# A selective-scan, mixture-of-experts and feed-forward layer: each state's two half scans become one, under new engine orders

**Profile.** One profiled execution on the slowest core, in us unless ns is written; L12 is line 12 of the kernel. 1 busy time (PEld: TensorE's weight loads), 2 busy tenths in 40 slices (PEclk: granted clock), 3 DMA queues, 4 the chain that ended last, 5 costly groups with the idle time before them and its releaser, 6 DMA issues.

```text
span 852.7 us, 14265 instructions
## 1 busy us (share of the span) xinstructions
PE 652.5 (77%) x4267; PEld 529.3 (62%) x4322; DVE 706.2 (83%) x1458; ACT 517.1 (61%) x970; POOL 558.3 (65%) x452
## 2 busy tenths in 40 slices
...
GB/s 110 123 127 121 127 146 208 244 265 163 146 221 241 204 118 229 201 214 169 171 236 249 177 120 223 237 210 154 209 190 228 140 198 185 107 219 181 132 37 26
DMA packets 82088, 149.32 MB, mean 175 GB/s; under 512 B 9404, under 2 KB 51144, under 8 KB 81992
## 3 DMA queue, kind: packets, MB, share of 16 engines
...
...
## 4 chain that ended last, share of the span: by engine, by line
PE 32%; DVE 30%; issue 13%; POOL 12%; ACT 6%; DMA 5%; DVEq 1%; SPq 1%; another core or an unknown queue 0%; POOLq 0%; ACTq 0%
DVE state L1304 8%; DVE state L1318 7%; PE psU L767 6%; POOL prod L1350 5%; PE psT L781 5%; PE psY L637 4%; DVE psB L1299 4%; PE psD L661 3%; POOL rows_in L1371 3%; DMA xT_sb<-in_xT 2%; DMA weights<-in_w_pack 2%; DVE attn L1271 2%; PE psU L808 2%; PE psB L631 2%; PE psU L810 2%
## 5 line engine op out<-in xcount | busy, mean ns | idle before, releaser
L1350 POOL TENSOR_TENSOR prod<-state,c_wide 128x1024 f32<-128x1024 f32 x128 | 302.0, 2367 | 129.7 <-DVE state L1318 109.1
L1299 DVE TENSOR_TENSOR psB<-dx,psB 128x512 f32<-128x512 f32 x256 | 166.7, 684 | 19.3 <-PE psB L631 9.6
L631 PE MATMUL psB<-parts,sel 128*128 128x512 bf16 x202 | 94.0, 470 | 109.7 <-DVE state L1318 65.0
L893 ACT ACTIVATE decay<-delta,a_sb 128x1024 f32<-128x1024 f32 x128 | 141.4, 1141 | 50.1 <-DVE state L1318 48.8
L637 PE MATMUL psY<-ident,prod 128*128 128x128 f32 x1024 | 169.5, 323 | 2.6 <-DVE state L1318 1.5
L1318 DVE TENSOR_TENSOR_SCAN state<-decay,state,psB 128x512 f32<-128x512 f32 x128 | 163.3, 1276 | 8.7
L637 PEld LDWEIGHTS psY<-ident,prod 128*128 128x128 f32 x1024 | 152.0, 170 | 11.6 <-issue 7.9
L1304 DVE TENSOR_TENSOR_SCAN state<-decay,psB 128x512 f32<-128x512 f32 x128 | 155.2, 1213 | 0.1
L934 ACT ACTIVATE hid<-psU,weights 128x128 f32<-128x128 f32 x352 | 100.2, 370 | 50.1 <-PE psU L767 48.4
L631 PEld LDWEIGHTS psB<-parts,sel 128*128 128x128 bf16 x256 | 26.3, 103 | 160.7 <-DVE state L1318 92.7
L767 PE MATMUL psU<-yT_sorted,weights 128*128 128x128 f32 x704 | 95.8, 280 | 10.1 <-DMA weights<-in_w_pack 4.1
...
...
## 6 DMA issues: line engine op xcount, KB each, us to landing
c_wide<-c_rows SPq DMA_DIRECT2D x128, 512.0 KB, 5.0
...
```

What stands on the lines that cost most here:

```text
L631: pe.matmul(tokens(psB, c, h), sel[:, s, :], parts[:, c.n % 2, h * HALF:h * HALF + c.hw], start=True, stop=True).then_inc(b_ready, 1)
L893: nc.scalar.activation(decay[:, g % NDECAY, w], delta[:, n % 2, w], ACT.Exp, scale=a_sb[:, s:s + 1]).then_inc(decay_ready, 1)
L1299: v.tensor_tensor(tokens(psB, c, h), dx[:, n % 2, h * HALF:h * HALF + c.hw], tokens(psB, c, h), ALU.mult).then_inc(inp_ready, 1)
L1350: g_.tensor_tensor(prod[:, g % NPROD, w], state[:, g % NSTATE, w], c_wide[:, g % NC, w], ALU.mult).then_inc(prod_ready, 1)
```

**Timings so far.**

| | before |
|---|---|
| time, median of 3 runs | 859.77 us (859.2 to 875.19) |
| profiled execution: its own time, its span | 854.52 us, 852.7 us |
| DVE (VectorE) busy | 706.2 us (83%) |
| PE (TensorE) busy | 652.5 us (77%) |
| POOL (GpSimd) busy | 558.3 us (65%) |
| ACT (ScalarE) busy | 517.1 us (61%) |
| granted PE clock, mean | 0.851 of full speed |
| chain that ended last | PE 32%, DVE 30%, issue 13%, POOL 12%, ACT 6%, DMA 5% |

**Computes.**

```python
delta = softplus(x @ Wd + bd);  Bm = x @ WB + bB;  Cm = x @ WC + bC;  A = -exp(A_log)
def step(h, inps):
    x_t, d_t, B_t, C_t = inps
    bar_A = exp(minimum(d_t[:, :, None] * A, 2.0))
    bar_B = clip(d_t[:, :, None] * B_t[:, None, :], -2.0, 2.0)
    h = clip(bar_A * h + bar_B * x_t[:, :, None], -100.0, 100.0)
    y = sum(h * C_t[:, None, :], axis=-1) + x_t * D_param
    return (h, y)
# then: top-1 of 4 experts (silu, hidden 512) weighted by its probability, added, layer norm;
# x + that, layer norm; an int8-weight gated feed-forward (hidden 384), added, layer norm
```

**Change tried.** The task `scan_rest` and the semaphore `first_scanned` are gone. `scan` still multiplies the two halves of psB, each as its spread arrives, then waits for both and scans all 1024 tokens with one instruction. The spread of both halves of the next state waits for the end of the whole scan. The order lists of all engines are new; those of VectorE are shown, with part of TensorE's. The steady list of VectorE has other tasks between some of the scans and none between others.

```diff
 PE_ORDER = [
...
-    (-2, "yT_turn"), (-1, "spread", 2, 0), (-1, "spread", 2, 1), (-2, "logits"), (0, "bc"), (-1, "spread", 3, 0),
-    (-2, "rank"), (-1, "spread", 3, 1), (-1, "skip"), (-1, "add", 0), (-1, "spread", 4, 0), (-1, "spread", 4, 1),
-    (-1, "add", 1), (-1, "spread", 5, 0), (-1, "spread", 5, 1), (-1, "add", 2), (0, "b_turn"), (-1, "spread", 6, 0),
...
+    (-2, "spread", 1, 0), (-2, "spread", 1, 1), (-3, "add", 15), (-1, "z"), (-3, "yT_turn"), (-2, "spread", 2, 0),
+    (-2, "spread", 2, 1), (-3, "logits"), (-1, "bc"), (-2, "spread", 3, 0), (-2, "spread", 3, 1), (-2, "skip"),
+    (-2, "add", 0), (-3, "rank"), (-2, "spread", 4, 0), (-2, "spread", 4, 1), (-1, "b_turn"), (-2, "add", 1),
+    (-2, "spread", 5, 0), (-2, "spread", 5, 1), (-2, "spread", 6, 0), (-2, "spread", 6, 1), (-2, "add", 2),
...
 DVE_ORDER = [
-    (-4, "stats", 0, 0), (-2, "scan_rest", 4), (-4, "aggr", 0, 0), (-2, "scan", 5), (-4, "centre", 0),
-    (-4, "affine", 0), (-4, "stats", 0, 1), (-2, "scan_rest", 5), (-4, "aggr", 0, 1), (-2, "scan", 6),
-    (-2, "scan_rest", 6), (-2, "scan", 7), (-1, "delta"), (-2, "scan_rest", 7), (-4, "combine", 1), (-2, "scan", 8),
-    (-4, "stats", 1, 0), (-2, "scan_rest", 8), (-4, "aggr", 1, 0), (-4, "ff_mul", 0, 0), (-4, "ff_mul", 0, 1),
-    (-2, "scan", 9), (-1, "b_max"), (-4, "ff_mul", 0, 2), (-4, "centre", 1), (-2, "scan_rest", 9), (-2, "scan", 10),
-    (-2, "scan_rest", 10), (-1, "bc_low"), (-4, "affine", 1), (-4, "stats", 1, 1), (-4, "aggr", 1, 1),
-    (-2, "scan", 11), (-1, "bound", 0), (-2, "scan_rest", 11), (-4, "stats", 0, 2), (-4, "aggr", 0, 2),
-    (-2, "scan", 12), (-2, "scan_rest", 12), (-2, "scan", 13), (-1, "dx"), (-3, "router_pick"), (-2, "scan_rest", 13),
-    (-1, "bound", 1), (-1, "over"), (-4, "ff_mul", 1, 0), (-4, "ff_mul", 1, 1), (-2, "scan", 14),
-    (-4, "ff_mul", 1, 2), (-2, "scan_rest", 14), (-1, "flag"), (-4, "stats", 1, 2), (-4, "aggr", 1, 2),
-    (-2, "scan", 15), (-2, "scan_rest", 15), (-1, "scan", 0), (-1, "scan_rest", 0), (-1, "scan", 1),
-    (-1, "scan_rest", 1), (-1, "scan", 2), (-2, "router_shift"), (-1, "scan_rest", 2), (-2, "slots"), (-1, "scan", 3),
-    (-3, "combine", 0), (-1, "scan_rest", 3), (-1, "scan", 4),
+    (-4, "bound", 0), (-7, "stats", 0, 2), (-7, "aggr", 0, 2), (-5, "scan", 12), (-4, "dx"), (-5, "scan", 13),
+    (-6, "router_pick"), (-4, "bound", 1), (-4, "over"), (-7, "ff_mul", 1, 0), (-7, "ff_mul", 1, 1), (-5, "scan", 14),
+    (-7, "ff_mul", 1, 2), (-4, "flag"), (-7, "stats", 1, 2), (-7, "aggr", 1, 2), (-5, "scan", 15), (-4, "scan", 0),
+    (-4, "scan", 1), (-4, "scan", 2), (-5, "router_shift"), (-4, "scan", 3), (-5, "slots"), (-6, "combine", 0),
+    (-6, "stats", 0, 0), (-6, "aggr", 0, 0), (-4, "scan", 4), (-6, "centre", 0), (-6, "affine", 0), (-4, "scan", 5),
+    (-6, "stats", 0, 1), (-6, "aggr", 0, 1), (-4, "scan", 6), (-4, "scan", 7), (-3, "delta"), (-6, "combine", 1),
+    (-4, "scan", 8), (-6, "stats", 1, 0), (-6, "ff_mul", 0, 0), (-3, "b_max"), (-6, "ff_mul", 0, 1), (-4, "scan", 9),
+    (-6, "aggr", 1, 0), (-6, "ff_mul", 0, 2), (-4, "scan", 10), (-6, "centre", 1), (-6, "affine", 1), (-3, "bc_low"),
+    (-6, "stats", 1, 1), (-6, "aggr", 1, 1), (-4, "scan", 11),
 ]
...
 DVE_LAST = [
-    (-1, "scan_rest", 2), (-1, "scan", 3), (-1, "scan_rest", 3), (-1, "scan", 4), (-1, "scan_rest", 4),
-    (-1, "scan", 5), (-2, "router_shift"), (-1, "scan_rest", 5), (-1, "scan", 6), (-1, "scan_rest", 6),
...
+    (-1, "scan", 3), (-1, "scan", 4), (-2, "router_shift"), (-1, "scan", 5), (-1, "scan", 6), (-1, "scan", 7),
+    (-2, "slots"), (-1, "scan", 8), (-3, "combine", 0), (-1, "scan", 9), (-3, "stats", 0, 0), (-1, "scan", 10),
+    (-1, "scan", 11), (-3, "aggr", 0, 0), (-1, "scan", 12), (-2, "router_pick"), (-1, "scan", 13), (-1, "scan", 14),
...
             def spread_b(c, s, h):
 
                 g = S * c.n + s
-                p = c if s > 0 else CHUNKS[c.n - 1]
-                if h == 0 and g > 0 and p.halves == 2:
-                    pe.wait_ge(first_scanned, c.twos0 + s if s > 0 else p.twos0 + S)
-                else:
-                    wait(pe, state_ready, g)
+                wait(pe, state_ready, g)
...
                         dve.wait_ge(decay_ready, g + 1)
-                        dve.wait_ge(inp_ready, spreads + 1)
+                        dve.wait_ge(inp_ready, spreads + c.halves)
                         before = carry[:, s:s + 1] if c.follows else 0.0
-                        v.tensor_tensor_scan(state[:, g % NSTATE, 0:c.hw], decay[:, g % NDECAY, 0:c.hw],
-                                             tokens(psB, c, 0), before, ALU.mult, ALU.add
-                                             ).then_inc(first_scanned if c.halves == 2 else state_ready, 1)
+                        v.tensor_tensor_scan(state[:, g % NSTATE, 0:c.w], decay[:, g % NDECAY, 0:c.w], psB[:, 0:c.w],
+                                             before, ALU.mult, ALU.add).then_inc(state_ready, 1)
                     dve.nop()
-                    if c.halves == 1:
-                        keep_state(c, s)
-                if name == "scan_rest":
...
-                        v.tensor_tensor_scan(state[:, g % NSTATE, HALF:c.w], decay[:, g % NDECAY, HALF:c.w],
-                                             tokens(psB, c, 1), state[:, g % NSTATE, HALF - 1:HALF], ALU.mult, ALU.add
-                                             ).then_inc(state_ready, 1)
```

More of the change, by code:

```diff
@@ L70 @@
 PE_ORDER = [
[L71 to L80, removed]
@@ L86 @@
[L86 to L90, removed]
+    (-3, "add", 9), (-3, "add", 10), (-3, "spread", 13, 0), (-5, "x_turn", 1), (-3, "spread", 13, 1), (-3, "add", 11),
@@ new lines @@
+    (-4, "up", 6), (-5, "x_rest", 1), (-4, "down", 5), (-5, "ff_up", 1, 0), (-5, "ff_up", 1, 1), (-4, "down", 6),
+    (-4, "up", 7), (-2, "b_spread", 1), (-3, "spread", 14, 0), (-5, "ff_up", 1, 2), (-3, "spread", 14, 1),
+    (-5, "ff_up", 1, 3), (-5, "ff_up", 1, 4), (-4, "down", 7), (-5, "ff_down", 1), (-5, "ff_part", 1, 0),
+    (-5, "ff_up", 1, 5), (-4, "up", 8), (-5, "ff_part", 1, 1), (-5, "ff_part", 1, 2), (-3, "spread", 15, 0),
+    (-3, "spread", 15, 1), (-4, "up", 9), (-4, "down", 8), (-3, "add", 12), (-4, "up", 10), (-4, "down", 9),
@@ new lines @@
+    (-2, "spread", 0, 0), (-2, "spread", 0, 1), (-3, "add", 13), (-4, "down", 10), (-3, "add", 14),
+    (-2, "spread", 1, 0), (-2, "spread", 1, 1), (-3, "add", 15), (-1, "z"), (-3, "yT_turn"), (-2, "spread", 2, 0),
+    (-2, "spread", 2, 1), (-3, "logits"), (-1, "bc"), (-2, "spread", 3, 0), (-2, "spread", 3, 1), (-2, "skip"),
+    (-2, "add", 0), (-3, "rank"), (-2, "spread", 4, 0), (-2, "spread", 4, 1), (-1, "b_turn"), (-2, "add", 1),
+    (-2, "spread", 5, 0), (-2, "spread", 5, 1), (-2, "spread", 6, 0), (-2, "spread", 6, 1), (-2, "add", 2),
@@ new lines @@
+    (-2, "add", 3), (-2, "spread", 7, 0), (-2, "spread", 7, 1), (-4, "x_turn", 0), (-4, "x_rest", 0),
+    (-4, "ff_up", 0, 0), (-2, "spread", 8, 0), (-2, "spread", 8, 1), (-4, "ff_up", 0, 1), (-2, "add", 4),
+    (-4, "ff_up", 0, 2), (-4, "ff_up", 0, 3), (-2, "add", 5), (-4, "ff_up", 0, 4), (-2, "spread", 9, 0),
+    (-2, "spread", 9, 1), (-4, "ff_up", 0, 5), (-2, "add", 6), (-3, "sort_turn", 0), (-2, "add", 7), (-3, "up", 0),
+    (-2, "spread", 10, 0), (-3, "sort_turn", 1), (-2, "spread", 10, 1), (-3, "up", 1), (-3, "down", 0), (-3, "up", 2),
@@ L91 @@
+    (-3, "down", 1), (-3, "sort_turn", 2), (-2, "spread", 11, 0), (-3, "down", 2), (-4, "ff_down", 0),
+    (-4, "ff_part", 0, 0), (-2, "spread", 11, 1), (-2, "add", 8), (-4, "ff_part", 0, 1), (-3, "up", 3),
+    (-1, "b_spread", 0), (-4, "ff_part", 0, 2), (-3, "up", 4), (-2, "spread", 12, 0), (-2, "spread", 12, 1),
+    (-3, "down", 3), (-3, "up", 5), (-3, "down", 4),
 ]
 ACT_ORDER = [
-    (-5, "sort_copy", 2), (-5, "silu", 3), (-4, "decay", 14), (-4, "decay", 15), (-6, "norm", 1, 1),
-    (-5, "result", 3), (-5, "silu", 4), (-6, "norm", 0, 2), (-5, "result", 4), (-5, "silu", 5), (-6, "x_high", 1),
@@ L95 @@
[L95 to L103, removed]
+    (-6, "result", 1), (-6, "sort_copy", 2), (-4, "x_scaled"), (-6, "result", 2), (-5, "decay", 15), (-6, "silu", 3),
@@ new lines @@
+    (-4, "decay", 4), (-3, "softplus"), (-3, "bc_copy"), (-4, "decay", 5), (-4, "decay", 6), (-4, "decay", 7),
+    (-4, "decay", 8), (-4, "decay", 9), (-6, "norm", 0, 1), (-6, "x_high", 0), (-4, "decay", 10), (-6, "x_low", 0),
+    (-4, "decay", 11), (-6, "gate", 0, 0), (-6, "gate", 0, 1), (-3, "widen"), (-6, "gate", 0, 2), (-4, "decay", 12),
+    (-4, "decay", 13), (-4, "decay", 14), (-5, "sort_copy", 0), (-5, "router_exp"), (-5, "silu", 0), (-3, "bc_mid"),
+    (-5, "sort_copy", 1), (-5, "silu", 1), (-5, "result", 0), (-5, "silu", 2),
@@ new lines @@
+    (-8, "scatter", 0), (-7, "prod", 3), (-9, "rstd", 0, 0), (-8, "scatter", 1), (-8, "scatter", 2),
+    (-8, "scatter", 3), (-8, "scatter", 4), (-7, "prod", 4), (-9, "rstd", 0, 1), (-9, "gather", 6), (-9, "gather", 7),
```

(96 more changed lines are left out.)

130 lines of the change are left out of this document (23 added, 107 removed), and 3 rows, old and new, of the table SP_ORDER.

**Outcome.** The kernel now needs 1.2% more time.

The kernel takes 871.17 us (869.2 to 873.07, four runs) against 860.88 us for the kernel before in the same comparison: 1.0118 times as long, 95% interval 1.0089 to 1.0147. It is slower by about 10 us. The ratio leaves out one run of the kernel before, of 875.19 us, that fell into a slower state of the chip. The profiled execution's own time is 869.2 us, its span 867.4 us, its mean granted clock 0.874. The profiled execution of the kernel before took 854.52 us, 5 to 6 us less than that kernel's median, so differences between the two traces come out a few us larger than the 10 us.

What follows compares the result with a forecast made beforehand. The prediction took VectorE to bound the scanning stretch. Holes of 35 us, less 12 us of existing waits and 7 us of saved scan cost, gave +16 us; it forecast 875 us, range 859 to 893.

Steps and rivals of the forecast that it cites:

- VectorE bounds the stretch with the scans: Scanning stage: VectorE is busy 94.9 us from 460 to 560 us, PE 84.4, so the change acts on the bound.
- the tail keeps its length: Last 90 us, after the last scan: the tail does the same work as before, as do ScalarE and GpSimd.
- a hole, idle time of VectorE, of 0.84 us: Before the multiplies: both halves wait for the scan's end; a state followed by nothing takes 4.4 us, 0.7 us more.
- Some 50 holes, 35 us: VectorE: four of 16 steady gaps empty, few fillers in the first two batches and the last; about 50 gaps, 35 us.
- the 12 us of waits that were there: Waits for the spread before the change, some 10 to 14 us, partly the same holes; taken off the loss as 12.
- the risk: TensorE works in order; a spread queued behind eight 0.32 us transposes can widen a hole, making a larger loss likelier.
- The one scan saves 0.05 to 0.15 us: VectorE: one scan of 2.35 to 2.4 us replaces 1.213 and 1.276; about 75 states save 4 to 11 us, summed as 7.
- The sum has no other term of VectorE: The sum counts only holes, waits already there and saved scan cost on VectorE: 35 - 12 - 7 us.
- The new orders leave the balance alone, but for their empty gaps: Order lists: the new steady order enters the sum only through its four empty gaps of 16.
- The sum of +16 us: Whole kernel: 35 us of holes less 12 of old waits and 7 of scan cost, all on the path while VectorE bounds.
- The other side, 848 us: Fillers cover nearly every hole and present psB waits, new orders shorten feed-forward PE waits: about 848 us; no separate chance given.

**Why the prediction was right, and which terms were off.**

The main cause of the 10 us: the spread of the first half of the next state's B over the partitions, which TensorE did during the second half scan, now starts when the whole scan has ended, and VectorE, which bounds the stage, idles meanwhile. With the new orders and two half scans back to back, that one wait alone moved the kernel from 863.24 to 884.92 us, 21.7 us, in the scanning stage. The granted clock was nearly the same in the two (0.867 and 0.862). The single scan gives part of it back: the same orders and the same late spread with one instruction take 871.17 us, 13.7 us less in the medians, and 1.1% of about 865 us, some 10 us, by the ratios to the kernel before (1.0229 and 1.0118). The new orders by themselves, with two half scans and the early spread, did nearly nothing (0.9962 times the kernel before, interval 0.9926 to 0.9998). The steps -3 + 22 - 14 in the medians give +5 us; with some -10 for the last, as the ratios have it, they give the measured +10 (1.0118). The kernel after was timed in another comparison than these runs, so its step is not known more closely.

Point by point:

- *VectorE bounds the stretch with the scans, and the tail keeps its length.* Right. The last scan ended 17.5 us later (735.46 for 717.98), the tail took 131.9 us for 134.7. That is 14.7 us between the two profiled executions, where the medians have 10.
- *A state with nothing behind its scan gets a hole, idle time of VectorE, of 0.84 us.* Wrong in size: the hole is 0.48 us, and the state takes 4.18 us where one took 3.70. The 0.84 us had been read from one second-half spread before the change, from the scan's end at 467.11 to the second multiply at 467.95, "with PE free". TensorE (PE) was not free. Its matmuls and its weight loads (PEld) before the change show eight transposes between the two halves' spreads, and the second spread starts 0.43 us behind the scan's end:

```profile
466.12 1.58 PE L637 MATMUL psY<-ident,prod 128*128 128x128 f32 x11
467.54 0.38 PE L631 MATMUL psB<-parts,sel 128*128 128x512 bf16 x1
```

```profile
466.34 0.10 PEld L631 LDWEIGHTS psB<-parts,sel 128*128 128x128 bf16 x1
466.45 1.01 PEld L637 LDWEIGHTS psY<-ident,prod 128*128 128x128 f32 x8
467.43 0.10 PEld L631 LDWEIGHTS psB<-parts,sel 128*128 128x128 bf16 x1
```

  After the change both halves stand together at the head of TensorE's queue in such a state. The one here waited 0.81 us, and its matmul starts 0.05 us behind the scan's end (386.08 for 383.74 + 2.29 = 386.03; the multiply follows at 386.51):

```profile
386.08 0.60 PE L620 MATMUL psB<-parts,sel 128*128 128x512 bf16 x2 [0.81 <-DVE state L1291]
```

- *Some 50 holes, 35 us, less the 12 us of waits that were there.* The net of 23 us came out at 19.9 (39.2 us of idle time before the multiplies for 19.3), but from other parts. 45 states have nothing behind their scan; their holes add up to 26.9 us, 35 of them 0.48 to 0.49 us, the longest 2.7. Another 10.7 us lie in states with other work, where the spread came late on TensorE, which the prediction had named as the risk.
- *The one scan saves 0.05 to 0.15 us in some 75 states with other work behind the scan, 7 us.* Against two half scans back to back it saves 10 to 14 us, near 0.1 us in each of the 128 states. It is less than 2.489 - 2.287 = 0.20 us, as the scan now waits for the second multiply (1.37 us from the first multiply to the scan, where it was 1.18). But this was not what the kernel before did: in 61 of its 128 states other work stood between the half scans, and with other work behind them too a state occupied VectorE for 3.48 us, less than the 3.57 us of now; where the halves stood back to back it was 3.70. Counted in the traces from each instruction's start to the next one's, without the holes, all multiplies and scans occupy 468.1 us before, 464.0 after, and 479.8 with two half scans back to back and the late spread. So against the kernel before the term is worth about 4 us.
- *The sum has no other term of VectorE.* The traces show two more. Counted in the same way, VectorE's idle time in the scanning stage grew by 26 us, of which 20 stand before the multiplies and 7 before the first instruction of the check for clipping (10.8 us before, 18.0 after); and its other work there took 4.5 us less.
- *The new orders leave the balance alone, but for their empty gaps.* Here the prediction saw the least. With the old orders the late spread alone makes the kernel 111 us slower (976.69 us against 865.37), and with the one scan besides 105 us (970.67 against 866.08). Under the new orders the late spread and the one scan together cost 8 us in the medians (871.17 for 863.24) and 14 us by the ratios. In the old lists the wait moves further where other work stands between the half scans: their ends lie 2.0 us apart in the mean, 1.4 where nothing stands between. That is not the whole of it, since with one scan nothing stands between. The old list of TensorE also has other tasks between the two halves' spreads in 10 of 16 states (4 in the new), and work that VectorE itself needs soon behind the wait. TensorE's matmuls stood at that wait for 229 us in all with the late spread alone, against 108 us before and 142 us with the new lists, and VectorE then waited for what stood behind it. How much each of these is worth was not measured on its own. The sum of +16 us was sound only because the orders were made for the late spread. That the spread's order mattered was named; that it decides between some 10 and 105 us was not.
- *The other side, 848 us, by fillers over nearly every hole.* It did not come: 39 us of holes remained.

Forecast and result agree in sign (+15 us, measured +10) and the range held. The mechanism, VectorE idle while the late spread runs, was right. That the sum of +16 us came so close is in part luck: the idle time before the multiplies was taken 3 us too high and the saving of the one scan 3 us too high, and some 6 us of other idle time and 4.5 us of other work saved were not counted; these errors offset each other.
